# A fused transformer block on eight cores: score operands moved to partitions 0 to 95, with new planner constants

## The diff under test

The six terms take partitions 0 to 95, term k in rows k, k+6, k+12 and so on; the three rows of maxima take 96 to 98. The product for the maxima contracts over rows 0 to 95, that for the scores over rows 0 to 98, where both took rows 0 to 111. Nothing has to be zero any more, so one clearing on GpSimd and one on VectorE go; the rows of ones shrink to three partitions. The planner gets new ranks, another arrival time for some inputs, another transfer time for a send and another time for `values`; 52 products on zeros at the start in place of 56.

```diff
-PAD = 16
-KM = PAD + KS
-TERMS = ((0, 2, PAD), (1, 1, PAD + 2 * DH), (2, 0, PAD + 4 * DH), (0, 1, PAD + 1), (1, 0, PAD + 1 + 2 * DH), (0, 0, PAD + 1 + 4 * DH))
+KM = KS + MROWS
+TERMS = ((0, 2, 0), (1, 1, 1), (2, 0, 2), (0, 1, 3), (1, 0, 4), (0, 0, 5))
...
-MAX_LEAD = (184.1, 87.0, 2323.5, -214.8)
-RANK_FIRST = -2375.2
-RANK_SCORES = (-2316.5, -858.6, 457.6, -849.6)
-RANK_VALUES = (-2138.0, 205.6, 3480.7, 798.0)
-RANK_CHAIN, RANK_NORM = -629.5, -1055.5
-RANK_SEND = (4614.9, 6210.0)
-MLP_LATE = (1826.1, 10.7, 611.9, 414.8)
-MLP_LAG = (-1438.2, 1537.0, 993.9, -1963.6)
-MLP_STEP = 157.4
+MAX_LEAD = (360.6, 296.2, 1511.5, 226.8)
+RANK_FIRST = -2236.4
+RANK_SCORES = (-15887.5, -7381.4, 7706.3, 5391.3)
+RANK_VALUES = (2835.1, 7243.7, 27573.7, 11982.9)
+RANK_CHAIN, RANK_NORM = 4515.6, 3174.8
+RANK_SEND = (3637.2, -1130.2)
+MLP_LATE = (-714.5, 4469.7, 7774.8, 3714.9)
+MLP_LAG = (-1543.1, 2684.9, 1261.3, -1555.9)
+MLP_STEP = 757.3
...
-START_WARM = 56
+START_WARM = 52
...
-ARRIVE = {"x0": 6400, "q0": 8700, "k0": 10300, "q1": 12200, "k1": 14100, "v": 17900, "x1": 19000}
-TRANSFER = {"send": (250, 1900), "max_place": (100, 1900), "load": (0, 1900)}
+ARRIVE = {"x0": 5000, "q0": 8500, "k0": 10100, "q1": 11900, "k1": 13800, "v": 17900, "x1": 19000}
+TRANSFER = {"send": (450, 1900), "max_place": (150, 1900), "load": (0, 1800)}
...
-                        eng.dma_start(slots[p0:p0 + 2 * DH:2, w, hf, f * PH:(f + 1) * PH, :].rearrange("p h s -> p (h s)"),
+                        eng.dma_start(slots[p0:KS:SPLIT, w, hf, f * PH:(f + 1) * PH, :].rearrange("p h s -> p (h s)"),
                                       part_of(f, w, n)).then_inc(placed[hf][f][w], 16)
...
-                sp.dma_start(slots[0:MROWS, 0, q0 // HALF, g * HG:(g + 1) * HG, q0 % HALF:q0 % HALF + w],
+                sp.dma_start(slots[KS:KM, 0, q0 // HALF, g * HG:(g + 1) * HG, q0 % HALF:q0 % HALF + w],
...
-            pool.memset(slots[0:PAD, 1, 0, :, :].bitcast(F32), ONES).then_inc(rows_ok, 1)
-            pool.memset(slots[0:PAD, 0, 1, :, :].bitcast(F32), 0.0).then_inc(rows_ok, 1)
+            pool.wait_ge(ident_ok, 4)
+            pool.memset(slots[KS:KM, 1, 0, :, :].bitcast(F32), ONES).then_inc(rows_ok, 1)
+            pool.wait_ge(rows_ok, 1)
...
-                pool.memset(slots[0:PAD, 1, 1, :, :].bitcast(F32), ONES).then_inc(rows_ok, 1)
+                pool.wait_ge(mask_ok, 4)
+                pool.memset(slots[KS:KM, 1, 1, :, :].bitcast(F32), ONES).then_inc(rows_ok, 1)
+                pool.wait_ge(rows_ok, 2)
...
-                    pe.wait_ge(zero_rows_ok, 1)
-                    pe.wait_ge(rows_ok, 1 if halves(c) == 1 else 3)
...
-                pe.matmul(dst[:, 0:k1 - k0], queries(slice(0, KM), g * HG + hh, i * P, P), keys(slice(0, KM), g * HG + hh, k0, k1 - k0),
+                pe.matmul(dst[:, 0:k1 - k0], queries(slice(0, KS), g * HG + hh, i * P, P), keys(slice(0, KS), g * HG + hh, k0, k1 - k0),
...
-            dve.memset(slots[0:PAD, 0, 0, :, :].bitcast(F32), 0.0).then_inc(zero_rows_ok, 1)
```

More of the change, by code:

```diff
@@ L125, in probs_used @@
     return len(before) - ring + 1 if len(here) >= ring else len(before) - len(here)
-MAX_LEAD = (184.1, 87.0, 2323.5, -214.8)
-RANK_FIRST = -2375.2
-RANK_SCORES = (-2316.5, -858.6, 457.6, -849.6)
-RANK_VALUES = (-2138.0, 205.6, 3480.7, 798.0)
-RANK_CHAIN, RANK_NORM = -629.5, -1055.5
-RANK_SEND = (4614.9, 6210.0)
-MLP_LATE = (1826.1, 10.7, 611.9, 414.8)
-MLP_LAG = (-1438.2, 1537.0, 993.9, -1963.6)
-MLP_STEP = 157.4
[L138 to L143, removed]
+MAX_LEAD = (360.6, 296.2, 1511.5, 226.8)
[7 more added lines that the diff above has]
+MLP_STEP = 757.3
+RANK_QK = ((-634.1, -2857.5), (819.0, -712.2))
+RANK_V = (819.3, 1360.5)
+RANK_FOLD = (-213.6, -4866.7)
+RANK_LOAD = 1268.0
+RANK_X1, RANK_FOLD_O, RANK_FFN_W = -2553.5, 2355.7, 2837.6
+PATIENCE = {"pool": 334.8, "pe": 34.2, "act": 71.9, "dve": 246.6}
 POOL_ROUNDS = (0, 1, 2)
@@ L266, in schedule @@
             if j == group[-1]:
-                step("values", (b, j), "pe", sum(ps(4 * (w - diagonal(c, jj)[0])) for jj in group) + 30, rank + RANK_VALUES[c],
+                step("values", (b, j), "pe", sum(ps(4 * (w - diagonal(c, jj)[0])) for jj in group) + 110, rank + RANK_VALUES[c],
                      [("exp", a), ("v.out", (halves(c) * TH // 2 - 1,))], None if group[0] else "po")
@@ L602, in build @@
             nth[("step", a)] = n + 1
-        ident_ok, mask_ok, ones_ok, po_zero, rows_ok, zero_rows_ok = (sem(n) for n in ("ident_ok", "mask_ok", "ones_ok", "po_zero", "rows_ok", "zero_rows_ok"))
+        ident_ok, mask_ok, ones_ok, po_zero, rows_ok = (sem(n) for n in ("ident_ok", "mask_ok", "ones_ok", "po_zero", "rows_ok"))
         x_loaded = [sem(f"x_loaded{n}") for n in range(2)]
@@ L1031, in scores @@
                 if (j, u) == (0, 0):
-                    pe.wait_ge(rows_ok, 3)
+                    pe.wait_ge(rows_ok, halves(c))
                     pe.wait_ge(mask_ok, 4)
```

## What the kernel has to compute

```python
# hidden_states [8, 1024, 256]; H = 16 heads of dh = 16; low-rank weights U, V of rank 48
x = layernorm(hidden, ln1_g, ln1_b)
Q, K, V = ((x @ U) @ V + b  for q, k, v)             # per head
attn = softmax(causal(Q @ K.T / sqrt(dh)))
h = hidden + (attn @ V) @ out_U @ out_V + out_b
y = h + gelu(layernorm(h, ln2_g, ln2_b) @ fc1_U @ fc1_V + fc1_b) @ fc2_U @ fc2_V + fc2_b
x = layernorm(hidden + y)
x = layernorm(x + fp8_gemm(bf16(x), kernel, input_scale, kernel_scale) + bias)
```

## Where the time went without the edit

| | |
|---|---|
| time, median of 3 runs | 239.13 us (238.85 to 239.94) |
| the profiled execution's own time | 240.22 us |
| its span, slowest core | 238.2 us |
| TensorE busy | 224.5 us (94%), with products on zeros that fill idle time early on |
| VectorE busy | 174.2 us (73%) |
| ScalarE busy | 141.1 us (59%) |
| GpSimd busy | 76.0 us (32%) |

### Its profile

How to read it: one execution, slowest core, us unless ns; L and a number is a source line. 1 busy time by engine, 2 the same in 40 slices (tenths; PEclk the granted TensorE clock), 3 DMA queues, 4 the chain that set the end, 5 groups by cost and what they waited for, 6 DMA issues and landing times.

```text
span 238.2 us, 6383 instructions; the slowest of 8 cores (235.2 to 238.2 us)
## 1 busy us (share of the span) xinstructions
PE 224.5 (94%) x2238; PEld 144.1 (61%) x2238; DVE 174.2 (73%) x573; ACT 141.1 (59%) x307; POOL 76.0 (32%) x147
## 2 busy tenths in 40 slices
PE   7899699999999999997999999999999999999980
PEld 7744564653545445673554455667776888889960
DVE  7625539969899888769787992999988107674895
ACT  1064333428767676726875723766887799876520
POOL 8874231698421010116003111103460100315321
PEclk9999979999999999999999999999999999999997
DMA  6985996763000500000000000000000000010002
GB/s 187 248 191 138 233 246 148 206 179 85 3 5 0 198 28 1 4 0 3 4 0 3 2 1 0 5 3 0 3 4 0 4 4 3 22 73 1 3 1 88
DMA packets 9263, 13.85 MB, mean 58 GB/s; under 512 B 1168, under 2 KB 7792, under 8 KB 9008
## 3 DMA queue, kind: packets, MB, share of 16 engines
q1 hardware_dynamic: 7216, 11.48, 17.9%
q10 hardware_dynamic: 2016, 1.97, 3.1%
HBM read 6.01 MB, written 1.05 MB: 30 GB/s over the span
## 4 chain that ended last, share of the span: by engine, by line
PE 80%; DVE 7%; POOL 4%; issue 3%; DMA 2%; SPq 1%; ACT 1%; POOLq 0%; DVEq 0%
PE bank L1055 15%; PE bank L1037 15%; PE bank L1016 14%; PE bank L954 6%; PE bank L1099 5%; PE bank L1105 5%; PE bank L1073 5%; PE bank L990 4%; PE bank L1040 3%; PE bank L1001 3%; DMA slots<-early_p 2%; PE bank L1092 2%; POOL slots L745 1%; POOL slots L744 1%; SPq L667 1%
## 5 line engine op out<-in xcount | busy, mean ns | idle before, releaser
L867 ACT ACTIVATE probs<-bank 128x512 f32<-128x512 f32 (+3 forms) x172 | 82.2, 530 | 28.4 <-PE bank L1040 19.5
L1238 DVE CUSTOM_DVE_ANT_0 trash<-bank,mask 128x128 bf16<-128x128 f32 (+3 forms) x128 | 59.1, 486 | 16.0 <-PE bank L1016 15.1
L1037 PE MATMUL bank<-slots 112*128 112x128 bf16 (+3 forms) x400 | 55.3, 244 | 0.1
L1016 PE MATMUL bank<-slots 112*128 112x512 bf16 (+1 forms) x192 | 48.8, 327 | 4.1 <-DMA slots<-early_p 2.7
L1235 DVE TENSOR_REDUCE mx<-bank 128x1 f32<-128x512 f32 x64 | 44.0, 688 | 4.8 <-PE bank L1016 2.9
L1037 PEld LDWEIGHTS bank<-slots 112*128 112x128 bf16 x400 | 30.9, 97 | 20.7 <-ACT probs L867 11.5
L1055 PE MATMUL bank<-probs,vs 128*17 128x128 f32 (+3 forms) x800 | 39.7, 322 | 0.0
L1016 PEld LDWEIGHTS bank<-slots 112*128 112x128 bf16 x192 | 17.0, 97 | 26.0 <-issue 6.2
L805 POOL TENSOR_SCALAR m_part<-mx 128x4 bf16<-128x4 f32 (+2 forms) x16 | 3.7, 234 | 74.4 <-DVE mx L1246 53.4
L1055 PEld LDWEIGHTS bank<-probs,vs 128*17 128x17 f32 x800 | 18.5, 97 | 10.1 <-issue 5.7
L1040 PE MATMUL bank<-mask_t,ident_b 128*128 128x128 bf16 x128 | 23.4, 220 | 0.0
(11 more groups left out here) (115 smaller groups left out, 309.3 us busy)
## 6 DMA issues: line engine op xcount, KB each, us to landing
slots<-early_p SPq DMA_DIRECT2D x36, 128.0 KB, 2.6
slots<-early_p ACTq DMA_DIRECT2D x12, 128.0 KB, 3.7
fc_w<-fc SPq DMA_DIRECT2D x1, 1280.0 KB, 6.1
early_u<-q_fold SPq DMA_DIRECT2D x2, 432.0 KB, 7.8
early_u<-k_fold SPq DMA_DIRECT2D x2, 432.0 KB, 9.6
early_u<-v_fold SPq DMA_DIRECT2D x1, 864.0 KB, 14.1
x<-hidden SPq DMA_DIRECT2D x1, 522.0 KB, 4.4
x<-hidden SPq DMA_DIRECT2D x1, 512.0 KB, 14.6
```

Source lines behind the costliest of these rows:

```text
L867: act.activation(p[:, u * at_once:(u + 1) * at_once, lo:w], ps[:, :, lo:w], ACT.Exp, scale=SCALE).then_inc(exp_done, 1)
L1016: pe.matmul(dst[:, 0:k1 - k0], queries(slice(0, KM), g * HG + hh, i * P, P), keys(slice(0, KM), g * HG + hh, k0, k1 - k0), start=True, sto ...
L1037: last = pe.matmul(dst[:, k * w + lo:(k + 1) * w], keys(slice(0, KM), h, j * P, P), queries(slice(0, KM), h, q0 + lo, w - lo), start=True, ...
L1238: dve.tensor_tensor_reduce(trash[:, k % TRASH, 0:w], a[:, 0:w], mask[:, HALF - w:HALF], 1.0, 3.0 * NEG, ALU.add, ALU.max, dst).then_inc(ro ...
```

## Timing with the edit

Faster: a run takes 0.88% less time than it did.

| | before | after |
|---|---|---|
| time, median of 20 runs each | 239.94 us | 237.51 us |
| ratio, 95% interval | | 0.9912 (0.9889 to 0.9934) |
| time of the profiled execution | 240.22 us | 239.18 us |
| span of the slowest core in it | 238.2 us | 237.1 us |
| span of the median core in it, die 0 / die 1 | 236.9 / 237.3 us | 233.9 / 234.1 us |

Runs in which one die was held at a much lower clock (258 to 269 us) occur with both kernels; they are in the medians above and are left out of the ratio and of all that follows. The profiled execution after the change was one of the longest of its 20 runs, 1.7 us above their median.

A forecast was written before the change was run, and what follows sets the result against it. Two stretches were taken to decide: the chain from input to first row maxima in the first 30 us, and TensorE, nearly gapless from about 45 us. Sum: 239.1 - 2.2 - 0.5 = 236.4 us, range 232.8 to 240.0 us.

The forecast's parts named there:

- The clearings take 2.2 us off the chain: Start, input to first row maxima: one clearing fewer ahead of rstd; second pair's rstd at 7.4 to 8.1, not 10.4 us.
- x lands near 5.2 us: Start of the kernel: VectorE begins its statistics when x lands, near 5.2 us; first pair's rstd at about 6.4 us.
- If the folded weights arrive in time: Condition on the 2.2 us at the start: the folded weights are the next thing the chain can wait for.
- The sends' rate decides how much arrives: Sends before the first maxima: full DMA engines decide how much of the 2.2 us arrives; rate taken as unchanged.
- An earlier start moves everything behind it: From about 45 us on: TensorE is busy nearly without a gap, so the start's gain should pass to the end.
- The new order is worth 0.5 us: Middle and tail: new order moves gaps of 1.3 us and up to 8 us either way; likeliest worth -0.5 us.
- No weight in the partitions: Products of 96 or 99 rows instead of 112 stream the same columns; nothing expected. Sends keep number and size.
- The slower side: Last chunk's MLP: new ranks start it too late, serial tail grows 4 to 5 us, 241 us; chance of slower 0.15.

## Looking back

### Why the prediction was right, and where it was off

The main cause of the 0.9% is one clearing of 3.5 us on GpSimd that stood ahead of the first rstd. Before the change, rstd started at 8.88 us on every core, whenever x came (4.96 to 6.82 us); after it, 1.32 us behind x. With both early clearings put back into the changed kernel the ratio to the kernel before was 0.9997 (0.9968 to 1.0027), with GpSimd's alone 0.9981 (0.9965 to 0.9997), with VectorE's alone 0.9921 (0.9887 to 0.9956), with none 0.9912 (0.9889 to 0.9934). The new order adds to this only once the clearings are gone.

- **The forecast and the time.** Forecast were 236.4 us against 239.1 us before, a gain of 2.7 us; measured were 237.51 us against 239.94 us, a gain of 2.4 us by the medians and of 2.1 us (0.0088 of 239.94) by the ratio. The direction and the mechanism held, and the time lies in the forecast range. The two terms of the sum, 2.2 us for the clearings and 0.5 us for the order, do not hold one by one: taking the clearings away gave 1.3 us under the old order and 2.0 us under the new one, and the new order gave nothing with the clearings and some 0.8 us without them. That they add up to nearly the right sum is in part luck.
- **The clearings take 2.2 us off the chain.** Right in kind, somewhat too large. In the changed kernel, putting both back cost 0.9997 - 0.9912 = 0.0085, or 2.0 us of 239.94. Under the old order the clearings' removal alone gave 0.9947 (0.9916 to 0.9978), or 1.3 us: there TensorE had products on zeros and the preparation of weights queued ahead of the first product of Q, which came at 13.3 us on the median core and not, as under the new order, at 12.4 us. The forecast put the wait on GpSimd's queue, and there it was: with VectorE's clearing alone put back the ratio hardly moved (0.9921). The three-partition clearing that stays takes 3.51 us where the 16-partition one took 3.50 us, as estimated. The Trainium skill, "VectorE: DVE Perf Modes", section "Zero memsets can be issued as uint32 (trn2)", says that a memset takes one cycle per element whatever the type. No run here varies the type; 4,096 fp32 elements per partition took 3.47 us on VectorE, 0.85 ns each, on 3 and on 16 partitions alike.
- **x lands near 5.2 us.** This was read from one core. In the profiled execution after the change, x was there between 4.76 and 7.12 us, so the first rstd came 2.8 us earlier on the best core and 0.4 us earlier on the worst, 1.85 us on the median core. It did not make the gain of the slowest core smaller than that of the median one: over the runs, the slowest core's span had a median of 235.5 us after the change and 238.0 us for the kernel before, run beside the experiments, and the median core's 233.8 and 236.1 us. In the one pair of profiled executions the two gains were 1.1 and 2.95 us, because the execution after the change was one of the longest, with a fall of TensorE's clock on its slowest core.
- **If the folded weights arrive in time.** They came before x's normalised rows, so the chain did not wait for them last. But TensorE idled 1.82 to 2.49 us for them on cores 1, 4 and 6, and on 4 and 6 its clock fell soon after.
- **TensorE's clock was in no term.** It carries much of what the clearing cost. With GpSimd's clearing alone put back, 66% of the cores in all runs had a mean granted clock under 0.989, in the changed kernel 12%. The median span over all cores was 236.1 against 233.75 us, 2.35 us more; over those with a mean clock of 0.993 or more it was 234.7 against 233.6 us, 1.1 us more. By this estimate about half of the price is the later start itself and half the clock; no run holds the clock fixed, so this split is not shown.
- **The sends' rate decides how much arrives.** It took nothing away, though the DMA engines were full as said: their share of 0.77 from 15 to 30 us is a mean, and from 24 to 30 us it was above 1.0. From the first product of Q to the first one for the maxima the median core needed 15.4 us before and 14.6 us after.
- **An earlier start moves everything behind it.** Right, and closely so: from the first scores to the end every core took 186.0 or 186.1 us, one 186.5 us, with first scores at anything from 46.6 to 51.1 us.
- **The new order is worth 0.5 us.** Not shown as put. With the clearings in place the new constants alone gave 1.0004 (0.9974 to 1.0034). Without them the ratio was 0.9947 (0.9916 to 0.9978) under the old order and 0.9912 (0.9889 to 0.9934) under the new; these intervals overlap, so a further gain of 0.8 us is likely but not settled. In the single executions the first scores come 0.7 us earlier on the median core (48.65 to 47.95 us) and the rest takes 0.6 us longer (185.4 to 186.0 us), which nearly cancels.
- **No weight in the partitions.** Right. With the rows of a term two partitions apart instead of six, the changed kernel had 0.9918 (0.9884 to 0.9951) against 0.9912. The products of 96 and 99 rows took 327 and 244 ns on average, as those of 112 rows did. The Trainium skill, "SBUF — State Buffer", section "Door 1: The DMA port swizzle", says that DMA bandwidth depends on how many ports the partitions reach; by its formula 16 rows two apart reach 8 ports and 16 rows six apart from 0 reach 13. The trace leans that way, with the sends' median landing over the cores at 3.5 to 4.1 us two apart and 2.5 to 3.9 us six apart, and no run shows it in the time.
- **The slower side.** The fear was that the new ranks lengthen the serial tail by 4 to 5 us. What follows the first scores grew by 0.8 us in all on the median core (185.2 to 186.0 us). The new constants alone, in the kernel before, did as much.

### What to carry to other kernels

A small preparation ahead of the first work of an engine costs time if that work would otherwise be ready: look at what stands first in each engine's queue, not at busy shares (GpSimd was 32% busy). An event that starts at the same microsecond on all cores, while the input arrives at different times, points to a queue and not to data. A plan made for the late event keeps part of the gain back until it is made anew: here 1.3 us came with the old order and 2.1 us with the new one. And before a slow core is explained by the first thing that came late on it, look whether another core had the same later and still ended earlier, and where the granted clock was down.

### What was not expected of the hardware

TensorE's clock fell on some cores in the first 35 us. In the changed kernel, cores 2 and 4 got x 0.15 us apart, and yet their first product of Q started at 13.7 and 15.4 us, and they ended at 234.7 and 236.1 us. From the timeline and the windows of core 4 (columns of the windows: stretch and length; busy time of PE, PEld, DVE, ACT, POOL; granted clock, DMA share, GB/s):

```profile
9.35 0.64 PE L964 MATMUL bank<-early_u 96*32 96x256 f32 x8 [2.14 <-DMA early_u<-q_fold]
11.12 1.35 PE L956 MATMUL bank<-ident,early_x 128*128 128x128 f32 x8 [1.13 <-DVE early_x L1203]
12.83 1.08 PE L964 MATMUL bank<-early_u 96*32 96x256 f32 x8
```

```profile
11.00:12.00 1.00, 0.88 (x7) 0.88 (x8) 0.40 (x2) 0.18 (x1) 0.72 (x2) 0.91 1.04 240
12.00:13.00 1.00, 1.00 (x9) 0.67 (x11) 0.00 (x0) 0.66 (x2) 0.82 (x4) 0.50 1.06 249
13.00:14.00 1.00, 1.00 (x10) 0.19 (x7) 0.02 (x1) 1.00 (x2) 0.98 (x1) 0.50 1.19 276
14.00:15.00 1.00, 1.00 (x12) 1.00 (x11) 0.41 (x1) 0.10 (x1) 1.00 (x1) 0.50 0.85 193
```

TensorE had been idle for 2.14 us ahead of the first weight product (9.35 us) and for 1.13 us ahead of the transposes of x (11.12 us), and then the granted clock fell to 0.50, the lower level of 1.2 GHz, for some 3 us. Eight products for the weights took 1.08 us there and 0.64 us at full clock. On core 2, which was idle for 0.59 and 1.59 us at these places, the clock stayed at 1.00:

```profile
11.00:12.00 1.00, 1.00 (x9) 1.00 (x10) 0.26 (x1) 0.33 (x1) 0.85 (x3) 1.00 1.08 277
12.00:13.00 1.00, 1.00 (x15) 0.42 (x14) 0.07 (x1) 1.00 (x3) 0.80 (x4) 1.00 1.10 258
```

The length of one wait does not decide it: with both clearings put back, TensorE of core 4 waited 3.07 us in one piece for x's rows and the clock stayed at 1.00.

The new order has fewer products on zeros in the first 15 us (81 records against 105). With the clearings in place TensorE idles longer there: the kernel before with the new order alone, on core 1, waited 3.15 us for x's rows, its clock fell to 0.50, and its first product of Q came at 15.1 us on that core and 15.5 us on the median one, against 14.2 us with the old order and the same rstd time. In the profiled executions the clock fell before 18 us on seven of eight cores of that kernel and on one of the kernel before; without the clearings it fell on two under the new order and on none under the old one. This may be why the new order gains only once the clearings are gone; no run here tries the new order with more products on zeros. The Trainium skill, "TensorE: Matmul & The Clock Gate", section "HAM oscillation — how this bites in real kernels", describes such a fall after a wait for a DMA. The trace agrees in so far as the first wait on core 4 was for the weights' DMA; its waits, 2.14 and 1.13 us, are shorter than those of the example there.
